# Attention inside a fused layer: the value product on two column halves, units by head pair, batches unrolled

## The edit

The values become the stationary operand, 64 columns per head, and the transposed probabilities move, 128 columns at a time. The two heads of a pair write the two halves of the partitions of one bank, so that the output comes out transposed and its own transposes go. The row sums, which now lie along the moving axis, are inverted, widened by GpSimd to 128 x 512, transposed by TensorE into the first probability bank, copied by ScalarE, and multiplied in by VectorE. Units run by head pair (`i` outer, the two heads inner), and all eight batches are unrolled. The rotation's GpSimd work is issued in the order of the units, with the widening between. Score and projection products are as before.

```diff
-        rs = sb("rs", [P, 2, T4])
+        rs = sb("rs", [P, 2, 2, T4])
         Pm = sb("Pm", [P, 4, L])
         PT_ = sb("PTs", [P, 4, L])
-        O = sb("O", [P, 2, T4, 2 * DH])
+        rw = sb("rw", [P, T4, 2, DH])
+        rT = sb("rT", [P, L])
         OT = sb("OT", [P, 2, L])
         ps = [ctx.enter_context(nc.psum_tensor(f"aps{i}", [P, 512], F32)) for i in range(8)]
         S_BANK, PT_BANK, O_BANK, Q_BANK = ps[0:3], ps[3:5], ps[5:7], ps[7]
-        OT_BANK = O_BANK[1]
...
+        PU = 2 * T4
+        PAIRS = HA // 2
+        ALL = B * UNITS
         HALF = UNITS // 2
+        LATE = PU + 1
+
+        def where(u):
+
+            return u // PU % PAIRS, u % PU // 2, u % 2
+
+        def transposed(u):
+
+            pairs, i, hh = u // PU, u % PU // 2, u % 2
+            return (pt_done[1].sem, 2 * pairs + hh + 1) if i == T4 - 1 else (pt_done[0].sem, (PU - 2) * pairs + 2 * i + hh + 1)
...
+            def add(st, n):
+                pool.wait_ge(rot_done.sem, rot_done.at(st, n + 1))
+                nc.gpsimd.tensor_tensor(ra[:, n], ra[:, n], rb[:, n % 2], ALU.add).then_inc(add_done.sem, 1)
+
+            def scale(st, n):
+                if n == 0:
+                    pool.wait_ge(add_done.sem, add_done.at(st))
+                    pool.wait_ge(inv_done.sem, inv_done.at(st))
+                a3 = ra[:, n].rearrange("p (h c) -> p h c", c=DH)
+                nc.gpsimd.tensor_tensor(a3, a3, ss[:, n].unsqueeze(2).broadcast_to([P, HH, DH]), ALU.mult).then_inc(rope_done.sem, 1)
+
+            def widen(pair):
+
+                pool.wait_ge(rs_done.sem, pair + 1)
+                if pair:
+                    pool.wait_ge(r_ps.sem, pair)
+                nc.gpsimd.tensor_copy(rw[:], rs[:, pair % 2].rearrange("p h t -> p t h").unsqueeze(3).broadcast_to([P, T4, 2, DH])).then_inc(rw_done.sem, 1)
+
+            for n in range(len(KQ)):
+                add(0, n)
+            for n in range(len(KQ)):
+                scale(0, n)
+            for u in range(ALL + LATE):
+                pair, v = u // PU, u % PU
+                if u < ALL:
+                    st, here = beside(u)
+                    for e in here:
+                        if EVENTS[e][0] == "p":
+                            add(st, EVENTS[e][1])
+                    n = u % HALF - AT_UNIT[LAST_SUM] - 3
+                    if n in range(len(KQ)) and st < STAGES:
+                        scale(st, n)
+                if pair and v == 1:
+                    widen(pair - 1)
...
+            def r_out(pair):
+                act.wait_ge(r_ps.sem, pair + 1)
+                if pair:
+                    act.wait_ge(ot_done.sem, pair)
+                nc.scalar.activation(rT[:], PT_BANK[0][:], ACT.Copy).then_inc(r_done.sem, 1)
+
+            def exp(u):
+                pair, (_, i, hh) = u // PU, where(u)
+                w = P * (i + 1)
+                act.wait_ge(max_done.sem, u + 1)
+                if u >= 4:
+                    act.wait_ge(pt_ps.sem, u - 3)
+                if i == 0 and hh == 0 and pair >= 2:
+                    act.wait_ge(r_ps.sem, pair - 1)
+                nc.scalar.activation(Pm[:, u % 4, 0:w], S_BANK[u % 3][:, 0:w], ACT.Exp, bias=nmx[:, u % 4:u % 4 + 1],
+                                     accum_out=rs[:, pair % 2, hh, i:i + 1]).then_inc(p_done.sem, 1)
...
+            for u in range(ALL + LATE):
+                if u >= PU and u % PU == 4:
+                    r_out(u // PU - 1)
+                if u < ALL:
+                    st, here = beside(u)
+                    if u % UNITS == HALF and st < STAGES:
+                        act.wait_ge(proj.sem, proj.at(st - 1))
+                        load_z(u // UNITS + 1)
+                    for e in here:
+                        if EVENTS[e] == ("v", 0) and st >= 2:
+                            act.wait_ge(o_ps.sem, (st - 1) * HALF // 2)
+                        event(st, e)
+                    if u % HALF == AT_UNIT[LAST_SUM] + 2 and st < STAGES:
+                        root(st)
+                if u >= PU and u % PU in (0, 1) and u - 2 < ALL:
+                    widest_out(u - 2)
+                if u < ALL:
+                    exp(u)
...
+            def inverse_sums(pair):
+                dve.wait_ge(p_done.sem, PU * pair + PU)
+                r = rs[:, pair % 2].rearrange("p h t -> p (h t)")
+                nc.vector.reciprocal(r, r).then_inc(rs_done.sem, 1)
+
+            def o_out(pair):
+                dve.wait_ge(r_done.sem, pair + 1)
+                dve.wait_ge(o_ps.sem, T4 * pair + T4)
+                if pair >= 2:
+                    dve.wait_ge(y_ps.sem, pair - 1)
+                nc.vector.tensor_tensor(OT[:, pair % 2], O_BANK[pair % 2][:], rT[:], ALU.mult).then_inc(ot_done.sem, 1)
+
+            def add(pair):
+                dve.wait_ge(y_ps.sem, pair + 1)
+                if pair:
+                    dve.wait_ge(x_done.sem, pair)
+                b = pair // PAIRS
+                x = x_all[:, b * T4:(b + 1) * T4, :]
+                nc.vector.tensor_tensor(x, x, O_BANK[pair % 2][:].rearrange("p (t c) -> p t c", t=T4), ALU.add).then_inc(x_done.sem, 1)
...
-            units(0, range(LATE))
-            with dve.Fori(0, B - 1) as it:
-                units(it, range(LATE, UNITS + LATE))
-            units(B - 1, range(LATE, UNITS + LATE), False)
+            for u in range(ALL + LATE):
+                pair, v = u // PU, u % PU
+                if u < ALL:
+                    largest(u)
+                if u >= 2 and where(u - 2)[1] < T4 - 1 and u - 2 < ALL:
+                    pt_out(u - 2)
+                if pair and v == 1:
+                    inverse_sums(pair - 1)
+                if pair and v == 5:
+                    o_out(pair - 1)
+                if pair >= 2 and v == 0:
+                    add(pair - 2)
+                if u < ALL:
+                    st, here = beside(u)
+                    for e in here:
+                        event(st, e)
+                    if u % HALF:
+                        for e in beside(u - 1)[1]:
+                            sums(st, e)
+                    if u % HALF == AT_UNIT[LAST_SUM] + 2 and st < STAGES:
+                        inverse_rms(st)
...
+            def turn_p(u):
+                _, i, _ = where(u)
+                pe.wait_ge(p_done.sem, u + 1)
                 if u >= 2:
-                    sem, value = transposed(it, u - 2)
+                    sem, value = transposed(u - 2)
                     pe.wait_ge(sem, value)
-                for j in range(UN[u][1] + 1):
+                if u % PU == 2 and u >= PU:
+                    pe.wait_ge(r_done.sem, u // PU)
+                for j in range(i + 1):
                     last = nc.tensor.transpose(PT_BANK[u % 2][:, j * P:(j + 1) * P], Pm[:, u % 4, j * P:(j + 1) * P], ident[:])
                 last.then_inc(pt_ps.sem, 1)
 
-            def values(it, u):
-                h, i = UN[u]
-                sem, value = transposed(it, u)
-                pe.wait_ge(sem, value)
-                if i == 0 and h >= 2:
-                    pe.wait_ge(o_done.sem, o_done.at(it, h - 1))
-                if i == 0 and h % 2 and h >= 3:
-                    pe.wait_ge(x_done.sem, x_done.at(it, h // 2))
-                c0 = DH * (h % HH)
+            def values(u):
+                pair, (g2, i, _) = u // PU, where(u)
+                g, a = g2 // T4, g2 % T4
+                for hh in range(2):
+                    sem, value = transposed(u + hh)
+                    pe.wait_ge(sem, value)
+                if i == 0 and pair >= 2:
+                    pe.wait_ge(x_done.sem, pair - 1)
                 for j in range(i + 1):
-                    last = nc.tensor.matmul(O_BANK[h % 2][:, DH * i:DH * i + DH], PT_[:, u % 4, j * P:(j + 1) * P], V[:, h // HH % 2, j, c0:c0 + DH],
-                                            start=j == 0, stop=j == i)
+                    for hh in range(2):
+                        c0 = DH * (2 * a + hh)
+                        last = nc.tensor.matmul(O_BANK[pair % 2][DH * hh:DH * hh + DH, i * P:(i + 1) * P], V[:, g, j, c0:c0 + DH],
+                                                PT_[:, (u + hh) % 4, j * P:(j + 1) * P], start=j == 0, stop=j == i, skip_group_check=True)
                 last.then_inc(o_ps.sem, 1)
 
-            def out_pair(it, g):
-                pe.wait_ge(o_done.sem, o_done.at(it, 2 * g + 2))
+            def turn_r(pair):
+
+                if PU * pair + PU < ALL:
+                    sem, value = transposed(PU * pair + PU)
+                    pe.wait_ge(sem, value)
+                pe.wait_ge(rw_done.sem, pair + 1)
                 for t in range(T4):
-                    last = nc.tensor.transpose(OT_BANK[:, t * P:(t + 1) * P], O[:, g % 2, t, :], ident[:])
-                last.then_inc(ot_ps.sem, 1)
-
-            def out_product(it, g):
-                pe.wait_ge(ot_done.sem, ot_done.at(it, g + 1))
```

(162 more changed lines are left out.)

17 lines of the change are left out of this document (removed).

## What the kernel has to compute

```python
def _L0_attn_b_ref(x, wqkv, wo, q_norm_w, k_norm_w):
    ...
    B, T, C = x.shape
    H, D = (N_HEADS, HEAD_DIM)
    qkv = jnp.einsum('btc,oc->bto', x, wqkv)
    q, k, v = jnp.split(qkv, 3, axis=-1)
    ...
    q = _rmsnorm(q, q_norm_w)
    k = _rmsnorm(k, k_norm_w)
    ...
    q = _rope(q, cos, sin)
    k = _rope(k, cos, sin)
    scale = D ** (-0.5)
    attn = jnp.einsum('bhtd,bhsd->bhts', q, k) * scale
    causal = jnp.tril(jnp.ones((T, T), dtype=bool))
    attn = jnp.where(causal, attn, -jnp.inf)
    attn = jax.nn.softmax(attn.astype(jnp.float32), axis=-1).astype(q.dtype)
    out = jnp.einsum('bhts,bhsd->bhtd', attn, v)
    out = out.transpose(0, 2, 1, 3).reshape(B, T, H * D)
    return jnp.einsum('bte,ce->btc', out, wo)
```

## Where the time went without the edit

| | value |
|---|---|
| median of 3 runs | 2283.88 us |
| span of the profiled execution | 2294.1 us |
| TensorE busy, matmuls | 1674.5 us (73%) |
| TensorE weight loads, busy | 1341.8 us (58%) |
| VectorE busy | 1439.3 us (63%) |
| ScalarE busy | 890.5 us (39%) |
| GpSimd busy | 406.9 us (18%) |

### One profiled run, no edit

How to read it: one execution, slowest core, us unless ns; L and a number is a source line. 1 busy time by engine, 2 the same in 40 slices (tenths; PEclk the granted TensorE clock), 3 DMA queues, 4 the chain that set the end, 5 groups by cost and what they waited for, 6 DMA issues and landing times. The chain is left out here.

```text
span 2294.1 us, 34891 instructions
## 1 busy us (share of the span) xinstructions
PE 1674.5 (73%) x10792; PEld 1341.8 (58%) x10792; DVE 1439.3 (63%) x3604; ACT 890.5 (39%) x2035; POOL 406.9 (18%) x329
## 2 busy tenths in 40 slices
PE   3387387388267635473369999898998989999995
PEld 3267277277266423332147777777776777777785
DVE  4853753753732175738257777777777777777765
ACT  3030031031010132232146665566665656666553
POOL 2000000000000013113422223222223212223301
PEclk8555555555555756656569999999999999999998
DMA  1000000000000500000000000000000000000001
GB/s 28 1 1 1 10 0 0 10 0 0 0 0 3 147 19 1 1 0 0 0 1 1 1 2 1 2 2 2 2 2 2 1 2 1 1 2 2 1 1 37
DMA packets 29678, 16.58 MB, mean 7 GB/s; under 512 B 18320, under 2 KB 28080, under 8 KB 29360
## 3 DMA queue, kind: packets, MB, share of 16 engines
q10 hardware_dynamic: 11536, 9.57, 1.4%
q1 hardware_dynamic: 17952, 4.73, 1.0%
HBM read 12.20 MB, written 2.10 MB: 6 GB/s over the span
## 5 line engine op out<-in xcount | busy, mean ns | idle before, releaser
L1557 PEld LDWEIGHTS aps<-fs_tok,PTs 128*128 128x128 f32 x2560 | 342.4, 194 | 107.1 <-issue 56.9
L1557 PE MATMUL aps<-fs_tok,PTs 128*128 128x64 f32 x2560 | 350.8, 268 | 4.7 <-DVE PTs L1438 1.9
L1379 ACT ACTIVATE Pm<-aps,nmx 128x128 f32<-128x128 f32 (+3 forms) x512 | 269.4, 526 | 212.2 <-DVE nmx L1467 196.6
L1467 DVE TENSOR_REDUCE nmx<-aps 128x1 f32<-128x128 f32 (+3 forms) x512 | 245.6, 482 | 100.0 <-PE aps L1536 94.0
L1299 POOL TENSOR_TENSOR fl_tok<-fl_tok,rb 128x512 f32<-128x512 f32 x128 | 162.3, 1268 | 735.2 <-DVE rb L1413 735.2
L1520 PE MATMUL aps<-wqkvT,azT 128*128 128x512 f32 x384 | 218.2, 652 | 47.1 <-ACT azT L1317 26.0
L1544 PE MATMUL aps<-ident,Pm 128*128 128x128 f32 x1280 | 229.9, 278 | 16.2 <-ACT Pm L1379 14.1
L1533 PE MATMUL aps<-kTh,qTh 128*128 128x128 f16 (+3 forms) x512 | 155.3, 303 | 39.2 <-ACT Pm L1379 27.7
L1544 PEld LDWEIGHTS aps<-ident,Pm 128*128 128x128 f32 x1280 | 156.2, 143 | 34.0 <-ACT Pm L1379 24.3
L1438 DVE COPY PTs<-aps 128x128 f32<-128x128 f32 (+2 forms) x384 | 158.8, 414 | 11.5 <-PE aps L1544 10.4
L589 PE MATMUL ps<-VK,TT 128*128 128x64 f32 x256 | 55.7, 422 | 141.2 <-DVE TT L427 141.2
(11 more groups left out here) (253 smaller groups left out, 3263.3 us busy)
## 6 DMA issues: line engine op xcount, KB each, us to landing
band<-in_fir_z SPq DMA_DIRECT2D x8, 512.0 KB, 4.4
x_in<-in_x ACTq DMA_DIRECT2D x4, 512.0 KB, 3.9
out_x<-v_tok ACTq DMA_DIRECT2D x2, 1024.0 KB, 5.2
wqkvT<-in_wqkvT ACTq DMA_DIRECT2D x1, 1536.0 KB, 8.6
woT<-in_woT ACTq DMA_DIRECT2D x1, 512.0 KB, 9.6
rope<-in_rope ACTq DMA_DIRECT2D x1, 512.0 KB, 10.9
wqkv<-in_wqkv SPq DMA_DIRECT2D x1, 192.0 KB, 2.4
anti<-in_anti SPq DMA_DIRECT2D x1, 128.0 KB, 2.3
```

The lines of the kernel that those rows point to most:

```text
L1379: nc.scalar.activation(Pm[:, u % 4, 0:w], S_BANK[u % UNITS % 3][:, 0:w], ACT.Exp, bias=nmx[:, u % 4:u % 4 + 1], accum_out=rs[:, h % 2, i:i ...
L1467: nc.vector.tensor_reduce(nmx[:, u % 4:u % 4 + 1], S_BANK[u % UNITS % 3][:, 0:w], AX.X, ALU.max, negate=True).then_inc(max_done.sem, 1)
L1557: last = nc.tensor.matmul(O_BANK[h % 2][:, DH * i:DH * i + DH], PT_[:, u % 4, j * P:(j + 1) * P], V[:, h // HH % 2, j, c0:c0 + DH], start= ...
```

## On the chip

Run time went up by 0.8%.

| | before | after |
|---|---|---|
| median of 17 runs | 2290.51 us | 2311.66 us |
| ratio, 95% interval | | 1.008, 1.0059 to 1.01 |
| span of the profiled execution | 2294.1 us | 2309.0 us |
| TensorE busy, matmuls | 1674.5 us | 1626.5 us |
| TensorE weight loads, busy | 1341.8 us | 1177.3 us |

From the first output product to the last one's start (first and last of 64, in the timeline) the kernel before took 2255.3 - 1203.1 = 1052.2 us, the changed one 2269.7 - 1204.2 = 1065.5 us: of the 14.9 us between the two profiled executions, 13.3 lie in the attention's steady part.

The account below looks back on a forecast made before the run. The prediction took TensorE to set the pace from about 1170 to 2255 us, until VectorE's work is too close. Its sum was 2284 - 118 (values) + 20 (short groups) + 32 (chain) - 15 (drain) = 2203 us, range 2140 to 2315.

Parts of the forecast that it names:

- the shorter value product: Product with the values: 2560 records at 105 ns, 269 us, fall to 151 us, 118 less; 20 us back for short groups.
- TensorE sets the pace: From about 1170 to 2255 us, TensorE, busy 183.88 of 200 us, bounds the time, so shortening its stream counts.
- The halves work at once: Value product: records on two halves of 64 weight columns overlap, each costing half of 118 ns, as read from the FIR.
- The new chain, 0.5 us a pair, 32 us: On a probability bank: transposed sums, ScalarE's copy, then next transposes; 0.5 us per head pair, 64 times, 32 us added.
- The drain at each batch's end, 15 us: Without the batch loop, TensorE's drain at each batch's end goes: some 2.5 us each, about 15 us saved in all.
- The way to a slower kernel: Value product: halves do not overlap, records cost 118 ns, 33 us more; sum 2334 us; slower given 0.21.

## Looking back

### Why the prediction was wrong

The forecast was 2203 us (2140 to 2315), faster at 0.72; the kernel was slower, 2311.66 against 2290.51 us, still within the range. The main cause of the loss: TensorE now waits in each head pair for ScalarE's copy of the transposed row sums, which holds a bank that the next probabilities need. The profile counts 64.1 us of it in 63 waits. With the sums' transposes and their copy one step earlier and all work kept, the kernel took 2267.23 us, 1.3% below the kernel before instead of 0.8% above it. The forecast failed more on another term: it took 98 us off for the shorter value product, and without that wait the changed kernel is only 15 us faster in the attention's steady stretch (first output product to the last) than the old one with its loop unrolled. So of the 109 us between forecast and measurement some 83 lie in that term, and 10 in the wait (an estimate from these stretches).

- *"TensorE sets the pace"*, read from 183.88 busy of 200 us, is the step that failed. In the kernel before with its loop unrolled, two fifths of the value product's records were left out, 107 us of TensorE's stream by 105 ns a record. The stretch of output products shortened by 12.6 us. A pair without projection work beside it fell from 12.20 to 10.64 us; the pair beside most of the key and query transposes stayed at 16.2, with TensorE's waits in it 1.4 us longer. A part of the 107 us went to the clock: TensorE's granted clock fell from 1.00 to 0.50 (1.2 GHz) for 3.4 us twenty times in that stretch, in place of nine, and without these falls some 27 us would have been won (an estimate). Either way most of the work was removed for nothing, from an engine busy more than nine tenths of the time. That the round of projections, scores, maxima, exponentials and transposes through in-order queues sets the time is argued from this, and which link of it is the longest stays open: 35 us less of VectorE's work in 700 us won 2.6 us in the whole stretch, and 30 us less of ScalarE's on top won nothing.
- *The halves work at once* was right. Sixteen records take 1.02 us, and each four more 0.22, 55 ns a record against the 59 forecast. Groups of 4, 8, 12 and 16 take 0.37, 0.59, 0.81 and 1.02 us, 2.79 us a pair; before, records of 105 ns made 4.2. That is 90 us less in TensorE's stream, before what the products ahead of a group lose; the sum put it at 118 - 20 = 98. The size was near; that it would come off the time was the error. The changed kernel with the earlier sums is only 1038.2 - 1023.1 = 15 us faster in the stretch than the unrolled old one, and some 4 of these come from seven falls of the clock against nine.
- *The new chain, 0.5 us a pair, 32 us*: right in kind, too small. The waits average 64.1/63 = 1.02 us, and putting the sums earlier won 42.4 us. The copy comes in ScalarE's order behind an exponential whose scores have just been made, so it starts late (at 1705.18 us, when the exponential begun at 1704.73 is through).
- *The drain at each batch's end, 15 us*: right for the unrolling alone, 14.0 us. The changed kernel also has no wait left at a batch's first unit, 16.8 us in 7 waits after unrolling; what that alone is worth was not tried.
- Two things were not in the sum. Beside most of the key and query transposes the changed kernel is slower even with the earlier sums: of the four intervals between output products in a half batch (four head pairs) this one takes 17.62 us, against 16.19 in the unrolled old kernel, and it took 17.59 with the wait for the sums. The other three are shorter at a granted clock of 1.00 (18.02 against 18.22, 14.54 or 16.02 against 16.88, 14.95 against 15.06). And the wait for the probabilities behind ScalarE's table loads grew from 14.1 to 32.3 us, where a pair's two short units now follow each other: a load from 1698.30 us took 1.28, and TensorE stood 1.77 us, until 1700.11. All falls of the clock in the changed kernel's stretch come just behind such a wait of 1.77 us; with one of them the interval of 18.02 takes 19.6. Both things are read from the traces. Moving the query transposes behind the value product, to fill the first, took 5.7 us more in the stretch, some 3 of them by the clock: its interval fell from 17.62 to 17.11 us, and the next rose by 0.7.
- *The way to a slower kernel*, 2334 us because the halves do not overlap, missed the reason: they do. Even with all records of one head ahead of the other's, a few overlapped, and the kernel took 2324.89 us.

### What to carry to other kernels

A high busy share doesn't make an engine the pace: leave out part of its work once, and look at the interval of one repeated instruction, stretch by stretch, before counting nanoseconds saved. When a change adds a transfer through a buffer that others rotate through, place it where its consumer and the next user of the buffer both come later; here one step earlier was worth 42 us, while all the rest of the change, the faster product included, won 15 us in the same stretch over the unrolled old kernel. Compare what a change wins in the stretches that carry only its own work with those that carry interleaved work, and compare intervals at the same granted clock: with records of the value product left out TensorE waited more, and its clock fell twenty times in place of nine.

### What the hardware showed beside that

**A group on column halves costs about 0.15 us before its first record counts** (0.37 us for 4, then 0.22 for each four more), and its weight loads no longer start under the product ahead of it. The timeline of the kernel after, both queues of TensorE:

```profile
1543.69 0.85 PEld L1588 LDWEIGHTS aps<-PTs,fs_tok 128*64 128x64 f32 x16 [0.76 <-issue]
1543.69 1.09 PE L1588 MATMUL aps<-PTs,fs_tok 128*64 128x128 f32 x16
```

The load and the product start together, and what ended the load queue's 0.76 us of idle time was issue, not data, while the projection just before ran 1.06 us to that start (1542.63 to 1543.69) in place of 0.86 where full-width transposes follow it (1703.18 to 1704.04). The Trainium skill, TensorEngine Tiling (Array Packing), Key Properties, says that a change of the tiling mode drains TensorE; the trace agrees, at 0.1 to 0.2 us a change.

**Records of the other half run ahead, but not far.** With all records of one head ahead of the other's, 8 took the same 0.59 us, 12 took 1.07 and 16 took 1.52: about four of them overlap (0.59 us holds four by four; 12 and 16 lose 0.26 and 0.50 us, two to five records at 110 ns, twice the 55 of a record that overlaps; an estimate).

**A copy of eight numbers took 1.12 us.** The timeline of the run with copies for the sums of squares:

```profile
1516.29 1.26 POOL L1299 TENSOR_TENSOR fl_tok<-fl_tok,rb 128x512 f32<-128x512 f32 x1 [2.08 <-DVE rb L1413]
1516.45 1.12 DVE L1427 COPY ss<-sqb 128x8 f32<-128x8 f32 x1
...
1520.74 0.19 DVE L1427 COPY ss<-sqb 128x8 f32<-128x8 f32 x1
```

The long copy ends when GpSimd's addition ends (1517.57 and 1517.55 us); the short one ran when that was nearly over. Of this run's 128 copies 60 took 1.12 or 1.13 us, and each of them ended 25 to 30 ns behind an addition. The reduction in its place took 0.207 us every time (0.205 to 0.210 over 128). The Trainium skill, SBUF — State Buffer, "SBUF: two separate sides", says that an f32 VectorE copy in a two-port mode and a GpSimd instruction hold one port pair in turn, for a whole instruction each; these rows agree as to the turn, and the copy's mode no row shows.
